# Chunk 7's four gates on VectorE ahead of chunk 6's row scaling, and constant matmuls in TensorE's gaps of the drain

## The edit

The gate of heads 4 and 5 of chunk 7 moves from GpSimd to VectorE, and VectorE does this gate and the last one before it scales the rows of chunk 6. The output projection then waits for VectorE's gates alone, and VectorE waits for GpSimd's row addition of chunk 6 before it overwrites `x2`. TensorE multiplies constants into `bankD`, whose content nobody reads: 2, 2 and 5 matmuls of 128x128 in the tail of chunk 6, 2, 2 and 7 in the tail of chunk 7, and 34 between the last ranking and the first transpose of sorted rows.

```diff
--- before.py
+++ after.py
@@ -401,7 +401,6 @@
                 to_bucket()
                 rstd_tokens(n - 1)
                 add_rows(n - 1, True)
-                gate(n, 2)
                 pool.wait_ge(fill_in[n - 1], 16)
                 rows_ready(n - 1)
                 to_bucket()
@@ -683,10 +682,7 @@
 
             def project_out_pair(n, j):
 
-                if j == 2:
-                    pe.wait_ge(y_done, 4 * n + 1)
-                else:
-                    pe.wait_ge(y_dve, min(j, 2) + 1)
+                pe.wait_ge(y_dve, j + 1)
                 for h in (2 * j, 2 * j + 1):
                     for b in range(B):
                         mm = pe.matmul([bankC, bankU[0][0]][b][:, 0:HID], yT[:, h, b * P:(b + 1) * P], wo[:, h, :],
@@ -769,6 +765,11 @@
                     pe.wait_ge(z_done, 2 * n + 1)
                     x_turn(n + 2)
                 turn_qk(n + 1, 1 - odd)
+
+            def spare_matmuls(count):
+
+                for _ in range(count):
+                    pe.matmul(bankD[:, 0:P], ident, cst[:, C_TRI], start=True, stop=True)
 
             def last_step():
                 n = NC - 1
@@ -782,8 +783,11 @@
                 pe.wait_ge(sc_done, 4 * n + 1)
                 project_out(n - 1)
                 pe.wait_ge(sc_done, 4 * n + 3)
+                spare_matmuls(2)
                 turn_x2(n - 1, bankB)
+                spare_matmuls(2)
                 logits(n - 1, bankB)
+                spare_matmuls(5)
                 turn_z(n, n - 1, False)
                 rank_tokens(n - 1, bankA)
                 pe.wait_ge(rank_read, n - 1)
@@ -791,8 +795,11 @@
                     mm = project_out_pair(n, j)
                 mm.then_inc(wo_mm, 1)
                 pe.wait_ge(lg_done, n)
+                spare_matmuls(2)
                 turn_x2(n, bankB)
+                spare_matmuls(2)
                 logits(n, bankB)
+                spare_matmuls(7)
 
             pe.wait_ge(id_in, 16)
             x_turn(0)
@@ -824,6 +831,7 @@
                 mm = pe.matmul(bankC[:, 0:E], cst[:, C_ONES], a[:, B - 1, :], start=(i == 0), stop=(i == 1))
             mm.then_inc(totals_mm, 1)
             pe.wait_ge(rank_read, NC)
+            spare_matmuls(34)
 
 
             def turn_rows(k):
@@ -1007,6 +1015,7 @@
             def add_last_residual(n):
 
                 eng.wait_ge(wo_mm, n + 1)
+                eng.wait_ge(rs_done, n)
                 for b in range(B):
                     ins = eng.tensor_tensor(x2[:, b, :], x_all[:, b, n, :], [bankC, bankU[0][0]][b][:, 0:HID], ALU.add)
                 ins.then_inc(x2_done, 1)
@@ -1072,8 +1081,9 @@
                 normalise_tokens(n - 1)
                 gate(n, 1)
                 place_tokens(n - 1, bankA, True)
+                gate(n, 2)
+                gate(n, 3)
                 scale_rows(n - 1, True)
-                gate(n, 3)
                 add_last_residual(n)
                 token_stats(n)
                 choose(n)
```

## What the kernel has to compute

```python
q, k, v, g = project(ln(x))                       # 8 heads, D=64, V=128
o = ((rotary(q) @ rotary(k).T) * D**-0.5 * decay) @ v
o = norm_per_head(o) * gn_weight + gn_bias
x = x + (o * silu(g)) @ Wo.T
f = ln(x); e = argmax(f @ centroids.T)            # one expert per token
fn = ln(f) * ln_g[e] + ln_b[e]
x = x + f + relu(fn @ W1[e] + b1[e]) @ W2[e] + b2[e]
```

## Baseline

| what | value |
|---|---|
| median of 3 runs | 301.95 us (301.85 to 302.05) |
| profiled execution, its own time | 303.16 us |
| its span | 301.3 us |
| TensorE granted clock, 215 to 220 us | 1.00 |
| 220 to 225 us | 0.78 |
| 225 to 230 us | 0.53 |
| 230 to 235 us | 1.00 |
| 235 to 240 us | 0.65 |
| 240 to 250 us | 0.50 |
| 250 to 255 us | 0.65 |
| 255 to 301 us | 0.97 |
| TensorE busy, 235 to 240 us | 1.85 us of 5.00 |
| TensorE busy, 240 to 245 us | 0.00 us of 5.00 |
| chain, last output projection (L692) | first matmul 228.22 us, last ends 232.64 us; steps of 0.43 us a pair of records until 229.68, of 0.22 us after |
| chain, first store of an output tile (L440) | 254.11 us, then 256.74, 258.63, 260.53 |

### Profiler output for the unedited kernel

One profiled execution on the slowest core, in us unless ns is written; L12 is line 12 of the kernel. 1 busy time (PEld: TensorE's weight loads), 2 busy tenths in 40 slices (PEclk: granted clock), 3 DMA queues, 4 the chain that ended last, 5 costly groups with the idle time before them and its releaser, 6 DMA issues.

```text
span 301.3 us, 7293 instructions
## 1 busy us (share of the span) xinstructions
PE 268.2 (89%) x2349; PEld 248.7 (83%) x2349; DVE 227.1 (75%) x785; ACT 163.0 (54%) x380; POOL 172.9 (57%) x199
## 2 busy tenths in 40 slices
PE   0799989999999999999999999998969319999990
PEld 0668968999998999999889989988968319999990
DVE  2589988786968787887779688785576816999990
ACT  2942484487349545744972584387173034666640
POOL 3064726851985597299639737972767501555552
PEclk9999999999999999999999999999977656999997
DMA  6999999999810001000000000000000033224300
GB/s 213 355 408 387 417 411 386 384 386 384 295 39 2 0 2 38 0 0 36 0 0 0 36 0 2 32 8 0 2 36 19 24 86 100 79 91 115 105 21 0
DMA packets 19211, 36.88 MB, mean 122 GB/s; under 512 B 2273, under 2 KB 8548, under 8 KB 18800
## 3 DMA queue, kind: packets, MB, share of 16 engines
q1 hardware_dynamic: 17680, 33.33, 31.4%
q0 software_dynamic: 1504, 3.22, 2.9%
HBM read 15.08 MB, written 21.92 MB: 123 GB/s over the span
## 4 chain that ended last, share of the span: by engine, by line
PE 70%; issue 10%; POOL 8%; ACT 3%; DMA 3%; DVE 3%; SPq 1%; POOLq 0%; DVEq 0%
PE bankU L719 10%; PE bankA L700 8%; POOL out L440 7%; PE bankU L655 6%; PE bankU L714 5%; PE bankA L680 2%; PE bankB L680 2%; PE bankB L728 2%; PE bankA L593 2%; PE bankC L728 2%; PE bankC L593 2%; PE bankA L594 2%; PE bankA L595 2%; PE bankB L593 2%; PE bankC L594 2%
## 5 line engine op out<-in xcount | busy, mean ns | idle before, releaser
L335 POOL TENSOR_TENSOR yT<-yT,sg 128x512 f32<-128x512 f32 x29 | 36.6, 1286 | 43.1 <-ACT yT L485 43.1
L468 ACT ACTIVATE z<-bankU,small 128x128 f32<-128x128 f32 x124 | 45.5, 486 | 26.8 <-POOL small L324 26.8
L319 POOL TENSOR_TENSOR small<-small,half_row 128x8 f32<-128x8 f32 (+3 forms) x34 | 41.5, 1219 | 25.3 <-DVE small L920 11.4
L440 POOL DMA_INDIRECT out<-sg,w_raw x23 | 22.3, 970 | 32.3 <-DVE sg L1178 32.0
L485 ACT ACTIVATE yT<-bankU,gn 128x256 f32<-128x256 f32 x64 | 30.0, 574 | 14.6 <-PE bankU L655 14.6
L917 DVE BATCH_NORM_STATS2 st_u<-bankU 128x6 f32<-128x128 f32 x128 | 26.9, 282 | 14.4 <-PE bankU L719 14.4
L719 PE MATMUL bankU<-v_sb,prob 128*128 128x128 f32 x256 | 32.6, 281 | 0.0
L719 PEld LDWEIGHTS bankU<-v_sb,prob 128*128 128x128 f32 x256 | 29.9, 191 | 1.8
L575 ACT ACTIVATE qkT<-w 128x512 f32 x23 | 14.5, 629 | 27.0 <-PE bankU L842 16.8
L1166 DVE TENSOR_SCALAR sg<-bankU,b_cur 128x128 f32<-128x128 f32 x92 | 25.9, 344 | 3.5 <-PE bankU L842 2.6
L329 POOL TENSOR_TENSOR rot_q<-rot_q,rot_sin 128x512 f32<-128x512 f32 x16 | 20.4, 1277 | 12.4 <-DVE rot_sin L911 12.4
(11 more groups left out here) (214 smaller groups left out, 724.6 us busy)
## 6 DMA issues: line engine op xcount, KB each, us to landing
bucket<-fill SPq DMA_DIRECT2D x8, 2112.0 KB, 21.1
w<-in_w SPq DMA_DIRECT2D x2, 2048.0 KB, 21.1
w_raw<-bucket SPq DMA_DIRECT2D x23, 132.0 KB, 2.2
w_raw<-in_wqkvg SPq DMA_DIRECT2D x3, 512.0 KB, 5.2
cst<-in_constants SPq DMA_DIRECT2D x1, 1536.0 KB, 9.5
bucket<-fill SPq DMA_DIRECT2D x1, 924.0 KB, 21.1
x_all<-in_x SPq DMA_DIRECT2D x2, 384.0 KB, 7.9
cst<-in_constants SPq DMA_DIRECT2D x1, 768.0 KB, 6.3
```

The costliest lines, as they stand in the source:

```text
L319: return pool.tensor_tensor(out_ap, in_ap, half_row[:, 0:in_ap.shape[1]], ALU.pow)
L335: pool.tensor_tensor(y, y, sg[:, ds(n % 2, 1), 2 * j:2 * j + 2, :].rearrange("p a h n -> p (a h n)"), ALU.mult).then_inc(y_done, 1)
L440: pool.indirect_dma_start(out=out.rearrange("b t d -> (b t) d"), in_=eout[:, k % RING, :], in_offset=None, out_offset=bass.IndirectOffsetO ...
L468: a = act.activation(z[:, b, h * V:(h + 1) * V], bankU[b][h % 2][:, (h // 2) * V:(h // 2 + 1) * V], ACT.Identity, scale=rs_u[:, b, h:h + 1 ...
```

## On the chip

New time over old: 0.9918, so faster.

The changed kernel takes 299.56 us (median of 6 executions, 298.69 to 300.44) against 302.0 us before (median of 6, 301.73 to 302.4). The ratio is 0.9918, with a 95% interval of 0.9896 to 0.9939: faster by 2.4 us, where 5.0 were forecast. The profiled execution took 300.44 us, its span is 298.4 us.

What follows compares the result with a forecast made beforehand. The prediction took chunk 7's drain to be bound by TensorE, paced by its clock, which stays low into the expert stage. 301.95 - 2.0 (drain) - 3.0 (expert stage) = 296.95, say 297.0 us; 8 times in 10 between 295.0 and 300.0.

Steps and rivals of the forecast that it cites:

- The sign: Whole kernel: faster by over 0.2% at 0.90, within 0.2% at 0.03, slower by over 0.2% at 0.07.
- the mechanism in the drain: Drain of chunk 7: filler holds TensorE's clock, ScalarE becomes the pace, and the projection ends near 230.25 instead of 232.64 us.
- moving the gates alone: Drain: would give almost nothing, since TensorE is still on the second pair of heads when GpSimd's gate ends at 229.9.
- The drain's sum, 2.0 us: Drain: 2.4 us from the earlier projection, about 0.4 us returned by chunk 6's delayed stores, net 2.0 us.
- 2.4 us for the projection: Drain: last quarter of the projection follows VectorE's last gate (near 229.0) and ends near 230.25 instead of 232.64 us.
- 0.4 returned by the later stores of chunk 6 on GpSimd: Drain: row scaling after the gates delays chunk 6's stores on GpSimd, which returns about 0.4 us.
- the 34 matmuls take 7.5 us; they just fit: Ahead of the expert stage: 34 matmuls at 0.22 us take 7.5 us, against a gap of 7.94 us.
- the way to a slower kernel: Filler fails to hold the clock, 34 matmuls last 14.6 us, 6.7 past the first rows: about 305.5 us; slower 0.07.
- four layers, half of a fifth and the transposes: Expert stage before 253.5 us: layers cost 1.06 and not 1.92 us with the clock up, saving some 3.4 us.
- the 3.0: Expert stage: net saving of 3.0 us, some 3.4 us from the clock less 0.4 us kept by latencies on VectorE.

## Looking back

### Why the prediction was wrong

The sign was right, and so was the mechanism in the drain; the measured 299.56 us lies in the range of 295.0 to 300.0. The size was not right: 5.0 us were forecast and 2.4 came. The profiled executions differ by 2.9 us in their spans. Of these, 1.48 us come from the drain, up to the first load (the first read of sorted rows), and 1.40 us from there to the second store of an output tile, behind which both kernels run alike.

**What moved the time: the clock in the drain.** The forecast was that filler, constant matmuls in TensorE's gaps, would hold the clock, and that moving the gates alone was worth almost nothing. With the small fillers the granted clock stays at 1.00 from 220 to 235 us, where before it was 0.78 from 220 to 225 and 0.53 from 225 to 230. Turning chunk 7's heads takes 1.94 us in place of 3.65, and the last projection ends at 230.55 us and not 232.64. With the gates moved and no filler it ended as late as before, VectorE having waited 2.38 us for it. With the change but without the 34 matmuls the kernel took 300.75 us against 302.0: 1.25 us, of the 2.4 that the change first gained and of the 1.8 that it gained when measured again (300.35 against 302.11).

**The drain's sum, 2.0 us, was nearly right.** Its terms were 2.4 us for the projection and 0.4 returned by the later stores of chunk 6 on GpSimd. They measured 2.09 and 0.41, and another 0.2 us went at chunk 7's own stores (the first took 1.20 us and not 1.04, and the last issue moved by 1.48 us in all). The 2.4 had the projection end behind VectorE's last gate. The gate ended near the forecast 229.0, at 229.10 us, but TensorE was still busy with the heads before: it ran the last twelve matmuls of the projection, 0.22 us apart from 227.60 us on, without a wait.

**The step that failed: "the 34 matmuls take 7.5 us; they just fit".** They did not start when TensorE was free. They stood behind a wait that left it idle for 1.26 us; the clock fell and they took 9.48 us, until 246.22, while the rows had landed near 244.8. From the first load to the first layer it took 4.40 us, before 3.62: 0.78 us lost. Placed ahead of that wait, the same 34 ran in 7.84 us at a granted clock of 1.00. The forecast spoke of a low clock only as the way to a slower kernel and did not look at the gap that the new order leaves ahead of the filler. The Trainium skill, TensorE: Matmul & The Clock Gate, Part 1 (The HAM clock gate), says that the same kernel sees a differing number of slow matmuls from run to run; the executions here agree, with mean clocks from 0.988 to 0.994 for one and the same kernel.

**The second step that failed: the expert stage at the low clock was counted too long.** The forecast had "four layers, half of a fifth and the transposes" run low before 253.5 us, to save 3.4 us, less 0.4. Its own terms give more than that: four and a half layers at 1.92 - 1.06 = 0.86 us are 3.9 us without the transposes. TensorE in the kernel before shows fewer layers:

```profile
249.67 1.92 PE L842 MATMUL bankU<-sg,qkT 128*128 128x128 f32 x8
...
251.59 1.92 PE L857 MATMUL bankU<-v_sb,sg 128*128 128x128 f32 x8
...
253.30 1.18 PE L842 MATMUL bankU<-sg,qkT 128*128 128x128 f32 x8
```

The first layer began only at 247.75, behind the second tile's transpose, and three whole layers ran at the low clock (247.75, 249.67 and 251.59). From the first layer to the second store it was 8.99 us, and 6.81 with the clock up: 2.18 us, not 3.0. Less the 0.78 above that leaves 1.40.

**Even a full clock did not give the 3.0.** With all the filler but the gates left where they were, the clock stayed at 1.00 and none of the first reads took over 2.3 us, and from the first load to the second store it took 10.13 us against 12.61 before: 2.48 us. With 42 matmuls ahead of the wait the clock stayed at 1.00 from 220 to 255 us too, yet the kernel took 300.18 us where the change took 300.35 on the same chip, and its second store began at 253.73 us against 253.70. TensorE then waited 1.40 us for the fourth tile's rows, whose read took 3.6 us from issue to landing, where it took 2.0 with the filler alone. The forecast had no term for a late read. With the gates alone, at the low clock, a read of 3.8 us cost TensorE a wait of only 0.66 us.

**The moved gates.** With the filler but GpSimd's gate kept, TensorE waited 1.43 us for it and the first load came 1.17 us later, yet the second store only 0.09 us: the filler ended at 245.8 us, as the rows landed, while in the change the rows lay waiting for it. The gain of the gates was turned into a wait behind the filler.

**What stays open.** The gates without filler took 301.3 us, a ratio of 0.9959 (0.9936 to 0.9981), though the profiled execution shows no gain in the drain. And the executions of one kernel differ by 1.6 to 2.4 us at nearly the same mean clock. Late reads are a possible cause: two profiled executions wait for one, the gates without filler 0.66 us and the kernel with 42 matmuls 1.40 us. What the unprofiled executions waited for is not shown.

### What to carry to other kernels

Filler that is to hold TensorE's clock should begin when the engine goes idle and last until its real work is there. With 1.26 us of idling ahead of it the level was lost in both profiled executions, and so it was after 1.77 us and 0.65 us of idling behind it. A short gap is no sure loss, though: with 42 matmuls the level held over gaps of 0.85 and 1.40 us. A fixed count of matmuls in front of real work is also a wait, and it takes its full length at either clock; compare its end at the low clock with the arrival of the data. Before crediting the clock with a stage's speed-up, see how far behind the next limit is, here the landing of each tile's rows.

### What had not been expected of the hardware

- A gap of 0.81 us ahead of the 34 matmuls left the clock at 1.00 (7.86 us for them), one of 1.26 us came with a fall in both profiled executions (9.48 and 9.33 us), but on 4 of the change's 16 executions the mean clock was 0.993 or more, as with the filler alone, where it did not fall. The two falls did not come at the same place: in the first measurement the granted clock was 1.00 until 237.0 us, 0.26 us into the filler, and when measured again it was 0.50 from 236.5 us on, before the filler began at 236.73. So the outcome near such a gap seems to differ from execution to execution; none of the four was profiled.
- GpSimd's row addition of chunk 6 took 1.25 us beside two gates on VectorE, against 0.73 us in chunk 7. The Trainium skill, SBUF — State Buffer, "Who interferes with whom", states that a VectorE instruction with two SBUF inputs contends with a GpSimd instruction that reads SBUF; the two gates read `yT` and `sg`, and the trace agrees.
- Reads of the same size were not equally quick: with the filler alone the first reads of sorted rows, up to 252 us, landed 1.9 to 2.3 us after their issue, while among those with 42 matmuls one took 3.6 us and with the gates alone one took 3.8 us. What made these two slow is not shown.
